# A decoder kernel on 8 cores: the second cross attention fed with raw rows, and its keys and the dense weights' halves made a stage earlier

## Chip, cores, metric

One Trainium2 chip, 8 of its cores, one launch. Each core works alone: there is no exchange between cores. The time is the device time in microseconds (us) of the slowest core. A core has TensorE (PE: matrix products and transposes, with PEld for its weight loads), VectorE (DVE), ScalarE (ACT), GpSimd (POOL) and SyncE (SP, which starts the transfers here). Engines run in parallel, each through its own list of instructions in order, and wait for each other on semaphores.

## What is computed

Two decoder layers on x (4 batches, 512 tokens, width 128): each is self attention, cross attention over a context of 77 tokens, and a mixture of experts, each with a layer norm ahead and a residual add behind. The stage that matters here is the cross attention of the second layer:

```
x = x + xattn(ctx, ctx, layernorm(x), mask)

# layernorm: (x - mean) / sqrt(var + 1e-5)
v = ctx.reshape(n, 77, 16, 8) @ Wv.T
k = ctx.reshape(n, 77, 16, 8) @ Wk.T
q = layernorm(x).reshape(n, lq, 16, 8) @ Wq.T
energy = where(mask == 0, -1e20, q . k)            # per head
attn = softmax(energy / sqrt(128))
out = (attn @ v).reshape(n, lq, 128) @ Wo.T + bo
```

Wq, Wk and Wv are 8x8 and shared by the 16 heads. The last stage (8 experts, two chosen per token) multiplies with `dense_1_w`, of which a high half (rounded) and a low half (what the rounding left) are both used.

## The kernel before, in words

`build` runs six stages: `stage_attention_0`, `stage_cross_attention_0` (called x0 below), `stage_experts_0`, `stage_attention_1` (a1), `stage_cross_attention_1` (x1), `stage_experts_1` (f1). Each stage is a block in which every engine has its own list, written by hand in the order in which it runs; at a block's end the engines meet, and only then does the next one start. Two cores share a batch: up to a1 both carry all four tiles of 128 tokens, from a1 on each carries two query tiles (`k.xq`, in the profile x_query).

`cross_attention` is the helper of x0 and x1 (x1: `masked`, two tiles, 16 heads; x0: four tiles, 8 heads). Its order in x1:

- DVE makes the row statistics and var + eps (L279 to L288), POOL raises it to -1/2 (`layernorm_pool`, L301), DVE writes the normalised rows z (L291), then the mask term `drop` (L1032) and the padded values (L1034).
- TensorE makes keys (L1165) and values (L1166) from the context, then 8 products with zeros that have no result (`keep_busy`, L257; 12 in x0), and then transposes z (L1240, L1243).
- ACT takes the keys out of PSUM (L1084), makes three high halves of the dense weights (L189), takes the transposed z out (L1116, L1118), and the queries (L1122) after their products (L1236).
- POOL spreads the keys over the heads' rows (`kb`, L1020), adds the output bias to x (L1022), and makes the eight low halves (L193), each behind its high half on ACT.
- A unit u is 128 tokens by 8 heads, four in all. Per unit TensorE puts the mask term (L1178) and the scores (L1185) into PSUM; DVE takes the maximum (L1046) and subtracts it (L1047) in two halves (`soften`); ACT does the exponential (L1091); TensorE transposes it (L1195), ACT copies that out (L1099), TensorE multiplies with the values (L1205), ACT copies (L1106), TensorE turns back (L1215), DVE divides by the sums (L1053, L1057); with both units of a tile done TensorE turns (L1225), ACT copies (L1113), TensorE projects (L1233), DVE adds (L1065).
- ACT's list has five more high halves in it, in three places (`meanwhile(1)`, `(2)`, `(3)`); the third, of two, stands ahead of `values_out(1)`, the copy L1106 of unit 1.

In a1 SP loads the dense weights in four transfers (L183). POOL clears query buffers and sets the padded values (L1739, L1746) and has nothing after that. TensorE opens a1 with 14 products with zeros, ahead of the transposes of z (L1954). In the first stage's end TensorE's last product is waited for by DVE's residual add (L766).

## Time and profile before

| | |
|---|---|
| median of 3 runs | 408.24 us (405.31 to 408.75) |
| the profiled execution's own time | 408.83 us |
| its span on the slowest core (core 5) | 407.1 us |
| spans of the eight cores | 402.3 to 407.1 us |
| busy on core 5: PE / DVE / ACT / POOL | 364.0 / 271.3 / 265.5 / 220.7 us |

The span runs from the first to the last instruction of a core; the device time stands 1.7 us over it. Starts are us from the span's start. A row of the timeline is a run of like instructions: start, time, engine, line, operation, what is written and read, the count, and in brackets how long the engine stood idle ahead of it and what ended that. PE's clock has two levels here, 2.4 GHz (1.00) and 1.2 GHz (0.50); the share granted is given by stretch.

### The profile page before, as it was taken

Reading aid. Unit: us, or ns where it says so; the run is one execution under the profiler, and the core shown is the slowest. Engines: PE = TensorE matmul, PEld = TensorE weight load, DVE = VectorE, ACT = ScalarE, POOL = GpSimd, SP = SyncE. Lnnn points to the kernel's source line nnn. Section 1 sums busy time; section 2 is a strip of 40 time slices with the busy share of each in tenths; the row PEclk is TensorE's granted clock in tenths of the full one; section 3 lists DMA queues with packets and bytes.
Section 4 is the critical chain, followed back from the end, with each engine's and each line's share of the span. In section 5 each row is a group of like instructions: output and inputs, shape, how many; then the busy total and the mean of one; then the engine's idle time right before and its main releaser. Section 6 shows DMA issues by size and latency. Waiting matters only on the chain. (4 is left out here: it accounts for less than half of the span.)

```text
span 407.1 us, 6717 instructions; the slowest of 8 cores (402.3 to 407.1 us)
## 1 busy us (share of the span) xinstructions
PE 364.0 (89%) x2146; PEld 247.4 (61%) x2146; DVE 271.3 (67%) x707; ACT 265.5 (65%) x568; POOL 220.7 (54%) x270
## 2 busy tenths in 40 slices
PE   8886799999889888999999999999877797988995
PEld 3665556665674536767777777755355564454795
DVE  3897687788217568598866666683578773735765
ACT  3797777887113727999889889862357674773552
POOL 4401988855207842589998888797220000880433
PEclk9998999999998989999999999999888989998599
DMA  6630000000000031622332331110540000000000
GB/s 144 133 86 2 1 2 0 2 2 0 2 0 2 2 101 46 162 76 60 101 103 65 92 105 37 42 53 0 180 129 2 0 2 0 2 2 0 1 2 13
DMA packets 28498, 17.86 MB, mean 44 GB/s; under 512 B 3560, under 2 KB 27568, under 8 KB 28464
## 3 DMA queue, kind: packets, MB, share of 16 engines
q1 hardware_dynamic: 28464, 17.44, 16.0%
q8 instruction: 17, 0.28, 0.4%
q14 instruction: 17, 0.14, 0.1%
HBM read 17.30 MB, written 0.13 MB: 43 GB/s over the span
## 5 line engine op out<-in xcount | busy, mean ns | idle before, releaser
L1589 ACT ACTIVATE f_act_h<-ps 128x512 f32<-128x512 f32 x80 | 47.3, 600 | 12.7 <-PE ps L251 10.2
L1605 DVE TENSOR_TENSOR f_hid<-f_act_h,ps 128x512 f32<-128x512 f32 x80 | 50.7, 677 | 4.0 <-PE ps L1484 4.0
L1452 POOL TENSOR_TENSOR f_hl<-f_hid,f_hh 128x512 fp32r<-128x512 f32 x39 | 50.9, 1308 | 2.6 <-ACT f_hh L1561 2.6
L1609 DVE TENSOR_TENSOR f_hl<-f_hid,f_hh 128x512 fp32r<-128x512 f32 x34 | 32.9, 967 | 26.8 <-ACT f_hh L1561 26.2
L1561 ACT ACTIVATE f_hh<-f_hid 128x512 fp32r<-128x512 f32 x73 | 46.0, 632 | 6.0 <-DVE f_hid L1605 6.0
L487 POOL TENSOR_SCALAR a_prob<-a_prob,a_rsum 128x130 f32<-128x130 f32 (+3 forms) x64 | 35.8, 576 | 17.0 <-DVE a_rsum L725 17.0
L1444 POOL TENSOR_TENSOR f_gl<-f_raw_g,f_gh 128x512 fp32r<-128x512 f32 x20 | 30.1, 1504 | 17.3 <-ACT f_gh L1545 17.2
L601 ACT ACTIVATE a_prob<-a_sc,a_nmax 128x130 f32<-128x130 f32 (+3 forms) x64 | 35.4, 556 | 6.2 <-DVE a_nmax L718 6.1
L301 POOL TENSOR_TENSOR ln_rstd<-ln_var_eps,mhalf 128x4 f32<-128x4 f32 (+1 forms) x6 | 5.5, 918 | 53.6 <-DVE ln_var_eps L288 51.9
L718 DVE CUSTOM_DVE_ANT_0 a_sc<-ps,a_bias 128x130 f32<-128x130 f32 (+3 forms) x64 | 28.1, 487 | 8.8 <-PE ps L840 5.4
L257 PE MATMUL ps<-nothing 128*128 128x512 bf16 x94 | 30.5, 488 | 3.8 <-PEq L1011 1.4
L249 PE MATMUL ps<-f_hh,f_dh 128*128 128x512 f32 x73 | 32.7, 448 | 0.0
L249 PE MATMUL ps<-f_xh,f_gh 128*128 128x512 f32 x80 | 32.4, 405 | 0.2 <-POOL f_gl L1444 0.2
L1448 POOL TENSOR_TENSOR f_dl<-f_raw_d,f_dh 128x512 fp32r<-128x512 f32 x20 | 27.9, 1397 | 7.1 <-ACT f_dh L1552 7.1
L250 PE MATMUL ps<-f_xh,f_gl 128*128 128x512 f32 x80 | 31.6, 395 | 0.0
L251 PE MATMUL ps<-f_xl,f_gh 128*128 128x512 f32 x80 | 31.6, 394 | 0.0
L732 DVE COPY a_pt<-ps 128x384 f32<-128x384 f32 (+1 forms) x40 | 22.3, 578 | 13.3 <-PE ps L849 13.3
L251 PE MATMUL ps<-f_hl,f_dh 128*128 128x512 f32 x73 | 28.8, 394 | 0.0
L250 PE MATMUL ps<-f_hh,f_dl 128*128 128x512 f32 x73 | 28.6, 391 | 0.0
L849 PE MATMUL ps<-ident,a_prob 128*128 128x128 f32 x160 | 23.0, 281 | 3.8 <-POOL a_prob L487 2.3
L849 PEld LDWEIGHTS ps<-ident,a_prob 128*128 128x128 f32 x160 | 17.2, 141 | 13.2 <-issue 6.3
L840 PE MATMUL ps<-a_kT,a_qT 64*128 64x130 f32 (+4 forms) x160 | 23.2, 413 | 1.3 <-DVE a_nmax L718 1.3
(336 smaller groups left out, 891.9 us busy)
## 6 DMA issues: line engine op xcount, KB each, us to landing
f_raw_g<-in_expert_gates SPq DMA_DIRECT2D x20, 256.0 KB, 3.5
f_raw_d<-in_expert_downs SPq DMA_DIRECT2D x20, 256.0 KB, 3.1
f_dense<-in_dense_pairs SPq DMA_DIRECT2D x4, 768.0 KB, 8.3
a_qn<-in_L_attn_w_q SPq DMA_DIRECT2D x1, 512.0 KB, 6.7
a_kn<-in_L_attn_w_kv SPq DMA_DIRECT2D x1, 512.0 KB, 8.8
a_vv<-in_L_attn_w_kv SPq DMA_DIRECT2D x1, 512.0 KB, 10.1
a_wo<-in_L_attn_w_out SPq DMA_DIRECT2D x1, 512.0 KB, 5.8
x_resid<-in_x SPq DMA_DIRECT2D x1, 256.0 KB, 3.5
```

Of the source, the lines that this page charges most:

```text
L249: pe.matmul(out, lh, rh, start=start, stop=False, skip_group_check=skip)
L250: pe.matmul(out, ll, rh, start=False, stop=False, skip_group_check=skip)
L251: return pe.matmul(out, lh, rl, start=False, stop=stop, skip_group_check=skip)
L257: pe.matmul(k.bank(bank), k.nothing[:], k.nothing[:].unsqueeze(1).to_broadcast([P, 4, P]), start=True, stop=True)
L487: last = pool.tensor_scalar(prob[:, g % 2, e, i, 0:keys(i)], prob[:, g % 2, e, i, 0:keys(i)], rsum[:, g % 2, e, i:i + 1], 0.0, ALU.mult, A ...
L601: act.activation(prob[:, g % 2, e, i, 0:keys(i)], sc[e][i][:], ACT.Exp, scale=-1.0, bias=nmax[:, g % 2, e, i:i + 1], accum_out=sums[:, g % ...
L849: last = pe.transpose(ps[:, bank, at:at + P], prob[:, h // 2 % 2, h % 2, i, NULLS + kt * P:NULLS + (kt + 1) * P], k.ident[:])
L1452: pool.tensor_tensor(hl[w % R][:], hid[w % R][:], hh[w % R][:].bitcast(F32), ALU.subtract).then_inc(s["hl_odd"], 1)
L1561: act.activation(hh[w % R][:], hid[w % R][:], ACT.Copy).then_inc(s["hh_done"], 1)
L1589: act.activation(act_h[w % RA][:], k.bank(HB[w % len(HB)]), ACT.Silu).then_inc(s["act_done"], 1)
L1605: v.tensor_tensor(hid[w % R][:], act_h[w % RA][:], k.bank(CB[w % len(CB)]), ALU.mult).then_inc(s["hid_done"], 1)
L1609: v.tensor_tensor(hl[w % R][:], hid[w % R][:], hh[w % R][:].bitcast(F32), ALU.subtract).then_inc(s["hl_even"], 1)
```

## The change

- a1's TensorE first makes two products into bank SB: `centre` times x1's query weights (`centre` is the identity less 1/128, made by POOL in x0), and x1's keys; then 13 products with zeros in place of 14. ACT copies both out (`wq_centred`, and the keys with their bias). POOL, after a1's own work, makes x1's `kb` and then, expert by expert, both halves of the dense weights (`split`), so that ACT makes none of them. Each of the four loads has a semaphore of its own.
- x1 transposes the raw rows of x instead of z. The mean goes out through the centred weights, and the reciprocal root (times the softmax's scale) is the exponential's per-row scale. The rows z are not written. DVE makes statistics, `drop`, values, and then `rsc` from the root. Keys, `kb` and the 8 products with zeros are gone from x1, as are its 8 high and 8 low halves.
- The first stage gets 4 products with zeros behind its last product; x0 has 7 instead of 12.

```diff
     def split(self, pool, done):
+        for n in range(self.LOADS):
+            pool.wait_ge(self.loaded[n], 16)
+            for e in range(n * self.PER_LOAD, (n + 1) * self.PER_LOAD):
+                pool.tensor_copy(self.high[:, e, :], self.raw[:, e, 0:self.UP]).then_inc(done, 1)
+                pool.wait_ge(done, 2 * e + 1)
+                pool.tensor_tensor(self.low[:, e, :], self.raw[:, e, 0:self.UP], self.high[:, e, :].bitcast(F32), ALU.subtract).then_inc(done, 1)
...
                 project(PAIRS - 1).then_inc(s["y_tok"], 1)
+                keep_busy(k, pe, 2, 4)
...
                 pool.wait_ge(k.z_ready, k.n_ln + 1)
+                if masked:
+                    pool.wait_ge(s["zTr"], 2)
+                else:
+                    pool.wait_ge(s["k_out"], 1)
+                    pool.tensor_tensor(kb[:], ...)
...
-                layernorm_vector(k, v, x, tiles, first=s["z_first"])
                 if masked:
+                    row_statistics(k, v, x, tiles)
                     v.tensor_scalar(drop[:], c.mraw[:], 0, -1.0e20, ALU.is_equal, ALU.mult).then_inc(s["drop_ready"], 1)
...
+                if masked:
+                    v.wait_ge(k.rstd_ready, k.n_ln + 1)
+                    v.tensor_scalar(rsc[:], k.rstd[:, 0:tiles], scale, None, ALU.mult).then_inc(k.z_ready, 1)
...
-                    act.activation(pr[u][:, part, :], sc[u % 2][:, part, :], ACT.Exp, scale=scale).then_inc(s["exp_done"], 1)
+                    if masked and n == 0:
+                        act.wait_ge(k.z_ready, k.n_ln + 1)
+                    act.activation(pr[u][:, part, :], sc[u % 2][:, part, :], ACT.Exp,
+                                   scale=rsc[:, u // U1:u // U1 + 1] if masked else scale).then_inc(s["exp_done"], 1)
...
-                meanwhile(1)
...
-                meanwhile(2)
...
-                meanwhile(3)
...
+                if masked:
+                    pe.transpose(ps[:, Z[0], 0:P], x[:, 0, :], k.ident[:]).then_inc(s["zTr"], 1)
+                    pe.transpose(ps[:, Z[1], 0:P], x[:, 1, :], k.ident[:]).then_inc(s["zTr"], 1)
+                else:
+                    pe.matmul(ps[:, K, 0:KC], c.wt[:, 1, :], c.ctxT[:], start=True, stop=True).then_inc(s["k_done"], 1)
...
-                keep_busy(k, pe, 0, 12 if tiles == NT else 8)
+                if not masked:
+                    keep_busy(k, pe, 0, 7)
...
+                pool.wait_ge(s["ctx_keys_out"], 1)
+                pool.tensor_tensor(k.kb1[:], ...).then_inc(k.keys_ready, 1)
+                k.dense.split(pool, s["dense_split"])
...
+                act.wait_ge(s["ctx_keys"], 1)
+                act.activation(k.wq_centred[:], ps[:, SB, 0:P], ACT.Copy)
+                act.activation(k.kT1[:], ps[:, SB, P:P + KC], ACT.Identity, bias=k.cross[1].bcol[:, 1:2]).then_inc(s["ctx_keys_out"], 1)
...
-                keep_busy(k, pe, PB, 14)
+                pe.matmul(ps[:, SB, 0:P], k.centre[:], k.cross[1].wt[:, 0, :], start=True, stop=True)
+                pe.matmul(ps[:, SB, P:P + KC], k.cross[1].wt[:, 1, :], k.cross[1].ctxT[:], start=True, stop=True).then_inc(s["ctx_keys"], 1)
+                keep_busy(k, pe, PB, 13)
```

(Where the diff shows "...", code is left out.) The order of instructions at two places. First TensorE at the start of x1, before the change; x_wt are weights, x_ctxT the context, ident the identity:

```order
L1165 MATMUL ps<-x_ctxT,x_wt 128x77
L1166 MATMUL ps<-x_wt,x_ctxT 77x128
L257 MATMUL ps<-nothing 128x512 x8
L1240 MATMUL ps<-ident,ln_out 128x128
L1243 MATMUL ps<-ident,ln_out 128x128
L1236 MATMUL ps<-x_zT,x_wt 128x128
L1178 MATMUL ps<-x_drop,ident_bf 128x4x77 x2
L1185 MATMUL ps<-x_kb,x_qT 128x4x77 x2
```

and the same place after it:

```order
L1182 MATMUL ps<-ident,x_query 128x128
L1183 MATMUL ps<-ident,x_query 128x128
L1186 MATMUL ps<-x_wt,x_ctxT 77x128
L1256 MATMUL ps<-x_zT,x_wq_centred 128x128
L1198 MATMUL ps<-x_drop,ident_bf 128x4x77 x2
L1205 MATMUL ps<-x_keys_by_head,x_qT 128x4x77 x2
```

The keys' product and the eight products with zeros are gone, and the transposes stand first and read the raw rows. Second, POOL in a1 and x1, before (f_wl are the low halves):

```order
L1746 MEMSET a_vpad 128x2048
L1730 UNCONDITIONAL_BRANCH
L107 ISA
L1012 UNCONDITIONAL_BRANCH
L301 TENSOR_TENSOR ln_rstd<-ln_var_eps,mhalf 128x2
L1020 TENSOR_TENSOR x_kb<-x_kT,x_local_mask 128x616
L1022 TENSOR_TENSOR x_query<-x_query,x_brow 128x256
L193 TENSOR_TENSOR f_wl<-f_dense,f_wh 128x512 x8
L325 MEMSET f_select 24x1024
```

and after, where the first three rows and the last pair are a1's; seven of the eight pairs of `split` are left out between the pieces:

```order
L1762 MEMSET a_vpad 128x2048
L1766 TENSOR_TENSOR x_keys_by_head<-x_keys,x_local_mask 128x616
L196 CAST f_wh<-f_dense 128x512
L198 TENSOR_TENSOR f_wl<-f_dense,f_wh 128x512
```

```order
L198 TENSOR_TENSOR f_wl<-f_dense,f_wh 128x512
L1746 UNCONDITIONAL_BRANCH
L112 ISA x2
L1025 UNCONDITIONAL_BRANCH
L312 TENSOR_TENSOR ln_rstd<-ln_var_eps,mhalf 128x2
L1039 TENSOR_TENSOR x_query<-x_query,x_brow 128x256
L336 MEMSET f_select 24x1024
```

The spread keys and both halves have moved ahead of the branch that ends a1.

## Rows read from the trace of the kernel before

**Rows 1.** Timeline of core 5, the start of x1 (columns: see above).
```profile
345.96 0.49 DVE L279 BATCH_NORM_STATS2 ln_stats<-x_query 128x6 f32<-128x128 f32 x2 [0.37 <-PEq L1730]
...
347.02 0.70 POOL L301 TENSOR_TENSOR ln_rstd<-ln_var_eps,mhalf 128x2 f32<-128x2 f32 x1 [49.32 <-DVE ln_var_eps L288]
...
348.17 0.32 PE L1240 MATMUL ps<-ident,ln_out 128*128 128x128 f32 x1
348.39 0.24 DVE L1032 TENSOR_SCALAR x_drop<-x_mraw 128x154 bf16<-128x154 int32 x1
...
348.52 0.28 ACT L1116 ACTIVATE x_zT<-ps 128x128 f32<-128x128 f32 x1 [0.22 <-PE ps L1240]
...
349.18 0.43 PE L1178 MATMUL ps<-x_drop,ident_bf 128*128 128x308 bf16 x2
349.38 0.37 ACT L1122 ACTIVATE x_qT<-ps,x_bcol 128x128 f32<-128x128 f32 x1 [0.32 <-PE ps L1236]
...
349.86 0.79 PE L1185 MATMUL ps<-x_kb,x_qT 64*128 64x308 f32 x4 [0.25 <-ACT x_qT L1122]
...
350.69 0.48 DVE L1046 TENSOR_REDUCE x_mx<-ps 128x4 f32<-128x308 f32 x1 [1.86 <-PE ps L1185]
```

**Rows 2.** Timeline of core 5, ACT's last high halves, and x1's end.
```profile
358.44 0.65 PE L1205 MATMUL ps<-x_pT,x_vpad 77*32 77x128 f32 x16
358.52 1.15 ACT L189 ACTIVATE f_wh<-f_dense 128x512 fp32r<-128x512 f32 x2
...
359.56 0.37 ACT L1106 ACTIVATE x_osb<-ps 128x256 f32<-128x256 f32 x1
...
366.54 0.29 DVE L1065 TENSOR_TENSOR x_query<-x_query,ps 128x128 f32<-128x128 f32 x1 [1.09 <-PE ps L1233]
...
367.22 0.49 DVE L279 BATCH_NORM_STATS2 ln_stats<-x_query 128x6 f32<-128x128 f32 x2 [0.39 <-PEq L1011]
```

**Rows 3.** Timeline of core 4, x1 with TensorE's clock at 0.50.
```profile
343.83 0.49 DVE L279 BATCH_NORM_STATS2 ln_stats<-x_query 128x6 f32<-128x128 f32 x2 [0.37 <-PEq L1730]
...
344.74 3.62 PE L257 MATMUL ps<-nothing 128*128 128x512 bf16 x8
...
350.96 0.48 DVE L1046 TENSOR_REDUCE x_mx<-ps 128x4 f32<-128x308 f32 x1 [4.26 <-PE ps L1185]
...
367.58 0.48 DVE L279 BATCH_NORM_STATS2 ln_stats<-x_query 128x6 f32<-128x128 f32 x2 [0.40 <-PEq L1011]
```

**Rows 4.** Windows of core 4: busy us by engine, TensorE's granted clock, DMA share, GB/s.
```profile
347.00:349.00 2.00, 1.85 (x7) 0.68 (x5) 0.00 (x0) 0.40 (x2) 2.00 (x3) 0.50 0.00 0
349.00:351.00 2.00, 1.81 (x9) 1.02 (x10) 0.04 (x1) 0.47 (x2) 2.00 (x3) 0.88 0.00 0
```

**Rows 5.** Timeline of core 5, the first stage's last add and the start of x0.
```profile
120.56 0.69 DVE L766 TENSOR_TENSOR x_resid<-x_resid,ps 128x512 f32<-128x512 f32 x1 [7.79 <-PE ps L878]
...
121.63 0.87 DVE L279 BATCH_NORM_STATS2 ln_stats<-x_resid 128x6 f32<-128x128 f32 x4 [0.38 <-PEq L447]
...
128.80 0.48 DVE L1046 TENSOR_REDUCE x_mx<-ps 128x4 f32<-128x308 f32 x1 [0.78 <-PE ps L1185]
```

**Rows 6.** Timeline of core 1, the start of x0.
```profile
121.91 0.87 DVE L279 BATCH_NORM_STATS2 ln_stats<-x_resid 128x6 f32<-128x128 f32 x4 [0.38 <-PEq L447]
...
128.22 0.46 DVE L1046 TENSOR_REDUCE x_mx<-ps 128x4 f32<-128x308 f32 x1
```

**Rows 7.** Timeline of core 5, POOL alone, a1 and x1.
```profile
295.90 1.80 POOL L1746 MEMSET a_vpad<- 128x2048 f32 x1
...
350.36 7.41 POOL L193 TENSOR_TENSOR f_wl<-f_dense,f_wh 128x512 fp32r<-128x512 f32 x6
```

**Rows 8.** The page, costliest groups: busy us, mean ns, then idle us before.
```profile
L1605 DVE TENSOR_TENSOR f_hid<-f_act_h,ps 128x512 f32<-128x512 f32 x80 | 50.7, 677 | 4.0 <-PE ps L1484 4.0
...
L1609 DVE TENSOR_TENSOR f_hl<-f_hid,f_hh 128x512 fp32r<-128x512 f32 x34 | 32.9, 967 | 26.8 <-ACT f_hh L1561 26.2
```

**Rows 9.** Timeline of core 5, a full-width softmax step of DVE in a1, POOL idle.
```profile
299.67 0.69 DVE L1785 CUSTOM_DVE_ANT_0 a_sc<-ps,a_mask 128x512 f32<-128x512 f32 x1
```

More of the change, by code:

```diff
@@ L176, in __init__ @@
         self.high, self.low = (sb(n, [P, NE1, self.UP], F32R) for n in ("wh", "wl"))
-        self.loaded = k.dense_loaded
-        self.high_out = None
+        self.loaded = [k.sem(f"f1_dense_loaded{n}") for n in range(self.LOADS)]
     def load(self, k, sp):
@@ L182, in load, with split @@
             experts = slice(n * self.PER_LOAD, (n + 1) * self.PER_LOAD)
-            sp.dma_start(self.raw[:, experts, :], k.dram["dense_pairs"][:, experts, :]).then_inc(self.loaded, 16)
-        sp.wait_ge(self.loaded, 16 * self.LOADS)
-    def make_high(self, act, experts):
-        for e in experts:
-            act.activation(self.high[:, e, :], self.raw[:, e, 0:self.UP], ACT.Copy).then_inc(self.high_out, 1)
-    def make_low(self, pool, e):
-        pool.wait_ge(self.high_out, e + 1)
-        pool.tensor_tensor(self.low[:, e, :], self.raw[:, e, 0:self.UP], self.high[:, e, :].bitcast(F32), ALU.subtract)
+            sp.dma_start(self.raw[:, experts, :], k.dram["dense_pairs"][:, experts, :]).then_inc(self.loaded[n], 16)
+        for n in range(self.LOADS):
+            sp.wait_ge(self.loaded[n], 16)
+    def split(self, pool, done):
+        for n in range(self.LOADS):
+            pool.wait_ge(self.loaded[n], 16)
[3 more added lines that the diff above has]
+                pool.tensor_tensor(self.low[:, e, :], self.raw[:, e, 0:self.UP], self.high[:, e, :].bitcast(F32), ALU.subtract).then_inc(done, 1)
 class CrossWeights:
@@ L270, in chain, with row_statistics @@
     return step
-def layernorm_vector(k, v, src, tiles=NT, first=None, twice=False):
+def row_statistics(k, v, src, tiles, twice=False):
     n = k.n_ln
@@ L288, in layernorm_vector @@
         v.tensor_scalar(k.ve[:, 0:tiles], k.mv[:, 0:tiles, 1], EPS, None, ALU.add).then_inc(k.var_ready, 1)
+def layernorm_vector(k, v, src, tiles=NT, first=None, twice=False):
+    n = k.n_ln
+    row_statistics(k, v, src, tiles, twice)
     v.wait_ge(k.rstd_ready, n + 1)
@@ L1181, in scores @@
                     if u == 0:
[L1182 removed]
+                        pe.wait_ge(k.keys_ready if masked else s["kb_done"], 1)
                     for a in range(2):
@@ L1235, in query @@
                 def query(g):
[L1236 to L1244 removed]
+                    pe.matmul(query_slot(g), k.wq_centred[:] if masked else c.wt[:, 0, :], of_tiles(zT, g), start=True, stop=True).then_inc(s["q_done"], 1)
+                if not masked:
+                    keep_busy(k, pe, 0, 7)
+                    pe.wait_ge(s["z_first"], 1)
+                    pe.transpose(ps[:, Z[0], 0:P], k.z[:, 0, :], k.ident[:]).then_inc(s["zTr"], 1)
+                    pe.wait_ge(k.z_ready, k.n_ln + 1)
+                    for t in range(1, tiles):
+                        last = pe.transpose(ps[:, Z[1], (t - 1) * P:t * P], k.z[:, t, :], k.ident[:])
+                    last.then_inc(s["zTr"], 1)
+                    pe.wait_ge(s["k_out"], 1)
                 pe.wait_ge(s["zT_out"], 1)
[L1246 removed]
                 query(0)
@@ L1302, in on_pool @@
         block_diagonal(k, k.cross[1], pool)
+        pool.tensor_scalar(k.centre[:], k.ident[:], -1.0 / P, 1.0, ALU.add, ALU.mult)
         constants.stack(k, pool)
```

50 lines of the change are left out of this document (20 added, 30 removed).

## The prediction

> **What bounds the kernel now.** I read the cores' spans first (the table above: 402.3 to 407.1 us, so the time is that of one unlucky core), then the timeline of the slowest core at the places that the change touches, and then the same places on other cores. Within a stage no engine is busy all the time; what ends a stage is a chain that hops between engines, and a stage can start only when the one before has ended on all of them. So a gain counts if it lies on such a chain.
>
> The chain at the start of x1 is in [rows 1]. The stage opens at 345.96. Statistics, the root on POOL (347.02, 0.70 long) and the normalised rows come first; TensorE transposes at 348.17, ACT takes that out at 348.52 and the queries at 349.38, the scores start at 349.86, and DVE takes the first maximum at 350.69, 4.73 us into the stage. From there DVE, ACT and TensorE work in a pipeline to the last add, which ends at 366.54 + 0.29 = 366.83 [rows 2]; the next stage opens at 367.22. On this core x1 is 367.22 - 345.96 = 21.26 us.
>
> The same stage on core 4 is another picture [rows 3]: it is 367.58 - 343.83 = 23.75 us, and the first maximum comes at 350.96, 7.13 us in. TensorE had the 0.50 clock there and left it only in the next two microseconds [rows 4]: its eight products with zeros took 3.62 us, 0.45 each, and stood ahead of the transposes, which were ready to go long before. All of the 2.4 us between the two cores arose ahead of the first maximum (7.13 - 4.73 = 2.40; 23.75 - 21.26 = 2.49). By the same pair of rows on each core, five of the eight show this stage at 23.7 us and three at 21.3; which core meets it changes from run to run, I take it.
>
> **The front of x1.** After the change TensorE transposes the raw rows at once. In [rows 1] the transpose started at 348.17; it now starts with the stage, at 345.96. Everything behind it keeps its distances: copy out 0.35 later (348.52 - 348.17), queries 0.86 after that, scores 0.48 after that, maximum 0.83 after that, so 345.96 + 2.52 = 348.48 in place of 350.69. That is 2.21 us. What else could be last there?
> - The mask term is needed by TensorE ahead of the first scores. DVE makes it after the statistics, which end before the root's start at 347.02; with its 0.24 it is there at 347.26 at the latest, and the mask product (0.43) still ends by 347.7, where the scores' own time would be 347.65. Worth 0.05 at most.
> - The keys are made a stage earlier. The values' product stays, and fits in the 0.5 us in which TensorE waits for ACT.
> - The root is done at 347.02 + 0.70 = 347.72, the scale a small DVE instruction later, and the first exponential wants it only after maximum and subtraction, past 349.4. A hidden wait. Queued behind it on DVE is the first maximum, at 348.48.
> - POOL adds the output bias when the transposes are done; the first add onto x comes at the stage's end.
>
> **ACT's high halves in x1.** Eight copies go. Three of them and the next three lie where ACT would wait for TensorE anyway; I count nothing for these. The last two (1.15 us at 358.52) stand ahead of the copy L1106, which started at 359.56 while its values were done at 358.44 + 0.65 = 359.09 [rows 2]. With 0.04 for the hand-over the copy comes 359.56 - 359.13 = 0.43 us sooner, and everything to the stage's end hangs on it through ACT's list. Bounds: 0 (if the transposes beside it are last) and 1.15. I take 0.43.
>
> So x1 loses 2.64 us on a core with the full clock: 21.26 becomes 18.6. With the low clock the products with zeros are no longer in the way. The three TensorE steps of the new chain, 0.35 + 0.5 + 0.8 = 1.65 us at most, double at worst; a part of each is hand-over, and I take 0.7. The first maximum is then at 2.52 + 0.7 = 3.2 in place of 7.13: 3.9 us, and 4.3 with ACT's term.
>
> **What moves into a1.** POOL has nothing there after its last memset, which ends at 295.90 + 1.80 = 297.70 [rows 7]. It now makes the spread keys, and eight pairs. A low half is 7.41 / 6 = 1.24 us [rows 7]. The copy that makes a high half on POOL has no row; the same memset at a quarter of its width gives 0.45 as the low end, the subtraction of two inputs 1.24 as the high one, and I take the latter, being an instruction on the same tile. Eight times 2.48 is 19.8, with 1.3 for the keys 21: POOL is done by about 319, and a1 ends past 345. There are 26 us of cover, and 5 more if the copies are quick. Waiting for the loads costs nothing that anyone waits for. ACT's two new copies stand in the time before its first copy of a1, in which it idles. TensorE gets two products of 128 and 77 columns in fp32 for one with zeros. By L1185 (616 such columns in 0.79) they are 0.26 us; a dummy at the low clock is 0.45 and half of it at the full one. The opening of a1 is therefore between 0 and 0.5 us longer where the low clock makes TensorE late, and I take 0.1.
>
> A1's softmax on DVE now runs beside POOL. A full-width step there is 0.69 us with POOL idle [rows 9]; in the experts' stage, where POOL subtracts all the time, L1605, with the same mix of one PSUM and one SBUF input at the same width, is 0.677 [rows 8]. L1609, with both inputs in SBUF, is 967 ns [rows 8]. So I count no slowing. The Trainium skill (GPSIMD Engine Reference, Specifications) says that GpSimd's SBUF interfaces are shared with VectorE and that instructions with two SBUF inputs or in a two-port mode contend. By that rule a1's steps go free too; only a copy between SBUF tiles would not, and a1's main loop has none.
>
> **The end of the first stage and x0.** Twelve products with zeros become four behind the last product of the first stage and seven in x0. On core 5, which had the 0.50 clock there, x0's first maximum was at 128.80 - 121.63 = 7.17 us, on core 1 with the full clock at 128.22 - 121.91 = 6.31 [rows 5, 6]. Five fewer at 0.45 each are 2.3 us less in TensorE's way, so the 0.86 are gained on a core like 5 and nothing on one like 1. By the same rows on each core three of eight are like 5. The four new ones run beside DVE's add of 0.69 (L766) [rows 5]: at full clock (half of 0.45) they take 0.9 us and end 0.2 after it. Cost between 0 and 0.9; I take 0.15. POOL's new instruction in x0 (`centre`, one tile) stands ahead of work that ends before the stage does: nothing.
>
> **The sum.** Core 5: 2.64 + 0.86 - 0.15 - 0.1 = 3.25 us. Its execution was 408.83 us, so 405.6; that one stood 0.59 over the median of the runs shown, so I give 405.0 for the median. A change of 1% is 4.1 us, and about the least that can be told from none here.
>
> **Rivals.**
> 1. *The slowest core is one with the low clock in x1.* Then the gain is 4.3 - 0.25 = 4.05, and 4.9 if it had it in x0 too: 403.3 to 404.2, say 403.7. For it: five of eight cores are so, and cores 1 and 7, both among them, come next behind core 5. Against: core 5, the slowest, was not. If it holds, x1's lengths over the cores draw together from 21.3 and 23.7 to about 18.6 and 19.4.
> 2. *The fillers cost their upper ends.* The new products in the first stage (0.9) and in a1 (0.5) both delay, nothing comes back in x0: 2.64 - 1.4 = 1.2 us, 407.0. For it: TensorE may reach a stage's end only when its last product is through. Against: DVE's add covers most.
> 3. *The clock stays low in x1 (slower).* The eight products with zeros are what brought it up. Core 4 paid 2.40 us in 4.73 us of work at 0.50, that is 0.51 per us. If the low level lasted for the remaining 16.1 us (350.69 to 366.83) too, that is 8.2 us more, against 2.6 gained and 0.25 lost: 408.24 + 5.8 = 414.1. It decides once more than 2.4 / 0.51 = 4.7 us of that rest stay low. Against: TensorE's real work at the low clock fills the first 5 us nearly as well as the fillers did. For: on core 4 it took the fillers to get up [rows 4]. The Trainium skill (TensorE: Matmul & The Clock Gate, Part 1) says the same: the throttled state is the default, and sustained activity releases it. By it alone, with nothing known of how dense the real work is, the time would be this rival's 414.1 or any part of the way to it.
> 4. *POOL and DVE contend in a1 (slower).* If DVE stretched like L1609 to L1605 (967 / 677, 43%) over POOL's 20 us, up to 8.6 us: 413. Two groups of rows speak against it.
>
> **Chances.** Forecast 0.50, rival 1 0.30, rival 2 0.14, rival 3 0.04, rival 4 0.02. Below 404.2 (faster by over 1%) are rival 1 and 0.08 of the forecast's spread: 0.38. Above 412.3 are rivals 3 and 4: 0.06. The rest, 0.56, is within 1%. The range, 401.9 to 407.7, takes in rivals 1 and 2 and the spread of the runs, which alone was 3.4 us over three.
>
> **What would show it.** Right: DVE's first maximum 2.5 us into x1 (3.2 with the low clock), x1 at 18.6 to 19.4 us, no high halves on ACT, POOL's pairs over by 325, a1 of unchanged length on cores with a like clock, and x0's first maximum 6.3 us in on every core. Wrong: x1's maximum waiting for the mask or the root; a clock of 0.50 past the first 6 us of x1; a1's softmax steps over 0.72; a gap over 0.6 us between DVE's last add in the first stage and x0.

## The result, and the profile after

The changed kernel takes 405.94 us (median), where the kernel before takes 408.2 in the same measurement: ratio 0.9961, 95% interval 0.9945 to 0.9976. It is faster by 0.4% (by the medians 2.3 us), inside the range and in the forecast's direction, but by less than the 3.2 us forecast. Executions in which one die of the chip was disturbed are left out of all means and ratios from here on.

Means over the executions whose cores are on record (40 of the kernel before, taken beside the experiments, and 19 of the changed one) say where the gain thinned out. The mean span of a core fell by 403.97 - 400.75 = 3.22 us. The slowest core stands 406.63 - 403.97 = 2.66 over that mean before and 404.01 - 400.75 = 3.26 after. The device time stands 1.72 over the slowest span before and 2.37 after, 0.64 more before rounding. 3.22 - 0.60 - 0.64 = 1.98, which is 408.36 - 406.38. The kernel before measured beside the changed one has a mean of 407.94, so some 0.4 us of the 1.98 is the difference between measurements, and the fall of a core's span may be as much less than 3.22.

One profiled execution of each, as the mean over the eight cores (a stage runs from the first statistics row to the next stage's):

| us | first stage | x0 | first experts | a1 | x1 | f1 |
|---|---|---|---|---|---|---|
| before | 118.22 | 23.31 | 142.85 | 55.55 | 22.80 | 37.64 |
| after | 118.00 | 23.04 | 143.05 | 55.69 | 20.38 | 36.25 |

x1 is 19.56 to 21.60 us long after the change. I had said 18.6 and 19.4. The timeline of the changed kernel on its slowest core, 7 (402.3 us), at x1's start and end; it answers to [rows 1] and [rows 3]:

```profile
343.94 0.42 DVE L1846 TENSOR_TENSOR x_query<-x_query,ps 128x256 f32<-128x256 f32 x1 [1.95 <-PE ps L2022]
...
344.74 0.49 DVE L284 BATCH_NORM_STATS2 ln_stats<-x_query 128x6 f32<-128x128 f32 x2 [0.37 <-PEq L1746]
344.74 0.45 PE L1182 MATMUL ps<-ident,x_query 128*128 128x128 f32 x1 [0.83 <-PEq L1746]
...
345.23 0.28 ACT L1139 ACTIVATE x_zT<-ps 128x128 f32<-128x128 f32 x1 [2.32 <-PE ps L1182]
...
346.39 0.37 ACT L1145 ACTIVATE x_qT<-ps,x_bcol 128x128 f32<-128x128 f32 x1 [0.67 <-PE ps L1256]
346.53 0.17 DVE L1056 TENSOR_SCALAR x_rsc<-ln_rstd 128x2 f32<-128x2 f32 x1 [0.37 <-POOL ln_rstd L312]
...
346.81 1.40 PE L1205 MATMUL ps<-x_keys_by_head,x_qT 64*128 64x308 f32 x4
...
348.25 0.48 DVE L1067 TENSOR_REDUCE x_mx<-ps 128x4 f32<-128x308 f32 x1 [1.56 <-PE ps L1205]
...
349.28 0.55 ACT L1113 ACTIVATE x_pr<-x_sc,x_rsc 128x308 f32<-128x308 f32 x1
...
366.34 0.48 DVE L284 BATCH_NORM_STATS2 ln_stats<-x_query 128x6 f32<-128x128 f32 x2 [0.39 <-PEq L1024]
```

The new chain is there: transposes with the stage, neither the mask nor the root waited for (`rsc` is done at 346.70, the first exponential starts at 349.28). The first maximum comes 348.25 - 344.74 = 3.51 us in. But the scores took 1.40, where they took 0.79 in [rows 1], and the windows of the same core say why (busy us, TensorE's granted clock, DMA share, GB/s):

```profile
341.00:343.00 2.00, 0.92 (x5) 1.00 0.00 0
343.00:345.00 2.00, 1.17 (x6) 0.57 0.00 0
345.00:347.00 2.00, 2.00 (x10) 0.50 0.00 0
...
351.00:353.00 2.00, 2.00 (x8) 0.50 0.00 0
353.00:355.00 2.00, 2.00 (x14) 0.87 0.00 0
```

TensorE was at the 1.2 GHz level until 353.5, 5.3 us past the first maximum. Core 0, the fastest, opened x1 at 2.4 GHz and lost it a microsecond later; windows and DVE's timeline of core 0, changed kernel:

```profile
341.50:342.50 1.00, 0.94 (x6) 1.00 0.00 0
342.50:345.50 3.00, 3.00 (x11) 0.50 0.03 5
345.50:349.00 3.50, 3.47 (x22) 0.94 0.00 0
```

```profile
341.52 0.49 DVE L284 BATCH_NORM_STATS2 ln_stats<-x_query 128x6 f32<-128x128 f32 x2 [0.38 <-PEq L1746]
...
344.77 0.48 DVE L1067 TENSOR_REDUCE x_mx<-ps 128x4 f32<-128x308 f32 x1 [1.30 <-PE ps L1205]
```

All eight cores have such a stretch in x1, some 3 to 9 us of it, and the first maximum is 3.24 to 3.52 us in on each. Before, three cores had none in x1.

POOL's work in a1 (changed kernel, core 7) answers to [rows 7], a softmax step of DVE beside it to [rows 9], and x0 and the end of the stage ahead of it to [rows 5]:

```profile
296.94 1.22 POOL L1766 TENSOR_TENSOR x_keys_by_head<-x_keys,x_local_mask 128x616 f32<-128x616 f32 x1
298.11 0.61 POOL L196 CAST f_wh<-f_dense 128x512 fp32r<-128x512 f32 x1
298.80 1.28 POOL L198 TENSOR_TENSOR f_wl<-f_dense,f_wh 128x512 fp32r<-128x512 f32 x1
...
312.18 1.27 POOL L198 TENSOR_TENSOR f_wl<-f_dense,f_wh 128x512 fp32r<-128x512 f32 x1
```

```profile
299.21 0.69 DVE L1807 CUSTOM_DVE_ANT_0 a_sc<-ps,a_mask 128x512 f32<-128x512 f32 x1
```

```profile
120.58 0.69 DVE L777 TENSOR_TENSOR x_resid<-x_resid,ps 128x512 f32<-128x512 f32 x1 [7.79 <-PE ps L889]
121.83 0.87 DVE L284 BATCH_NORM_STATS2 ln_stats<-x_resid 128x6 f32<-128x128 f32 x4 [0.56 <-PEq L458]
...
128.13 0.46 DVE L1067 TENSOR_REDUCE x_mx<-ps 128x4 f32<-128x308 f32 x1
```

POOL is done at 313.45, DVE's step is 0.69 as in [rows 9]. The stage ahead of x0 ends 121.83 - 120.58 = 1.25 after the add's start instead of 1.07 (1.24 or 1.25 on all eight cores, 1.06 or 1.07 before), and x0's first maximum is 6.30 us in.

### The profile page after: what moved, and what is told of

Same layout as the page of the kernel before. It is cut to its first block and busy times, and to the rows that moved or that the text cites. A ratio compares the mean times of both kernels' runs of the same rounds, so it can differ in the third digit from the quotient of the medians.

```text
span 402.3 us, 6706 instructions; the slowest of 8 cores (396.3 to 402.3 us)
## 1 busy us (share of the span) xinstructions
PE 359.9 (89%) x2138; PEld 244.4 (61%) x2138; DVE 272.8 (68%) x706; ACT 261.4 (65%) x561; POOL 226.2 (56%) x279
## 3 DMA queue, kind: packets, MB, share of 16 engines
q1 hardware_dynamic: 28464, 17.44, 16.1%
## 5 line engine op out<-in xcount | busy, mean ns | idle before, releaser
L743 DVE COPY a_pt<-ps 128x384 f32<-128x384 f32 (+1 forms) x40 | 22.2, 576 | 13.3 <-PE ps L860 13.3
L262 PE MATMUL ps<-nothing 128*128 128x512 bf16 x84 | 26.7, 478 | 2.7 <-PEq L1024 1.4
L851 PE MATMUL ps<-a_kT,a_qT 64*128 64x130 f32 (+4 forms) x160 | 25.0, 438 | 0.6 <-DVE a_nmax L729 0.6
```

Source lines behind the costliest of these rows:

```text
L262: pe.matmul(k.bank(bank), k.nothing[:], k.nothing[:].unsqueeze(1).to_broadcast([P, 4, P]), start=True, stop=True)
```

## The experiments

All in one table first. The time is the mean, the ratio is against the kernel before in the same measurement, x1 and f1 are means over the cores of the profiled execution, "outside" is the device time less the slowest span.

| kernel | runs | time | ratio, interval | x1 | f1 | outside |
|---|---|---|---|---|---|---|
| before | 40 | 408.36 | | 22.80 | 37.64 | 1.72 |
| changed | 19 | 406.38 | 0.9961 [0.9945, 0.9976] | 20.38 | 36.25 | 2.37 |
| e1 old x0 fillers | 10 | 406.79 | 0.9963 [0.9947, 0.9979] | 20.64 | 36.53 | 2.37 |
| e2 constant scale | 6 | 406.05 | 0.994 [0.992, 0.996] | 20.08 | 36.43 | 2.38 |
| e3 before, no x1 fillers | 7 | 410.05 | 1.0037 [1.002, 1.0055] | 23.75 | 36.02 | 1.72 |
| e4 a1's tail filled | 5 | 405.55 | 0.9923 [0.9902, 0.9944] | 18.82 | 37.67 | 2.37 |
| e5 before, split in a1 | 6 | 408.63 | 0.9999 [0.9972, 1.0027] | 22.64 | 37.24 | 1.70 |
| e6 = e4, halves back in x1 | 2 | 405.19 | 0.9926 [0.9895, 0.9957] | 20.44 | | 2.15 |
| e7 one semaphore | 4 | 405.45 | 0.9933 [0.9912, 0.9954] | 20.29 | 36.01 | 2.42 |
| e8 = e4, x1's tail filled | 2 | 403.61 | 0.9889 [0.9835, 0.9942] | 19.35 | 36.10 | 2.41 |
| e9 = e8, two at the end | 3 | 403.80 | 0.9883 [0.9815, 0.9951] | 18.91 | 36.20 | 2.33 |
| e10 before, e9's fillers | 8 | 406.51 | 0.995 [0.991, 0.9991] | 21.38 | 35.67 | 1.71 |
| e11 changed, normalised rows | 6 | 408.19 | 0.9989 [0.9953, 1.0025] | 22.12 | 36.79 | 1.96 |
| e12 = e9, f1 filled | 2 | 402.92 | 0.9859 [0.9791, 0.9928] | 18.93 | 35.24 | 2.42 |

(e6's x1 is that of cores 0 and 1, which alone of its profiled execution had the full clock throughout x1.) A filler is a product with zeros (`keep_busy`). The theory after the result was that the loss lies in TensorE's clock in x1's front, in a dearer exponential, and in x0's part being smaller than thought.

**e1: x0's part undone.**

```diff
-                keep_busy(k, pe, 2, 4)
...
-                    keep_busy(k, pe, 0, 7)
+                    keep_busy(k, pe, 0, 12)
```

> The changed kernel with one part undone: no products with zeros behind the first stage's last product, and 12 instead of 7 in x0. The changed kernel's median was 405.9 us, 2.3 under the kernel before. Theory A (the gain was lost in x1, to TensorE's clock): this part matters little, x0's length is 22.9 us on cores at full clock and 23.8 on those that opened it at 0.50, and the time is 0 to 0.9 us over the changed kernel. Theory B (the four products delay the first stage's end): the gap between the first stage's last add and x0 shrinks by 0.2 to 0.9 us and the time falls under the changed kernel by as much.

x0 went back to a mean of 23.54 us, with four cores at 23.8, where the changed kernel has 23.04; the core mean was 401.66 against 400.75. So this part is worth about half a microsecond to a core by the stage, and up to 0.9 by the span, but the ratios, 0.9963 and 0.9961, don't tell the two kernels apart. Without the four fillers x0 opened 1.07 or 1.08 us behind the last add's start on all eight cores, so they cost 0.18; the length of the whole stage ahead of x0 (118.20 against 118.00) varies by more than that.

**e2: the exponential's scale a constant.** The root is left out of x1's softmax.

```diff
-                                   scale=rsc[:, u // U1:u // U1 + 1] if masked else scale)
+                                   scale=scale)
```

> The changed kernel with x1's exponential given the constant scale again; this leaves out the layer norm's reciprocal root in x1, all else stays. Theory A (clock): the exponential's operand is not what costs; x1 stays within 0.2 us of the changed kernel's 19.6 to 21.6. Theory C (a scale read per row makes each of the eight exponentials 0.09 us longer, 0.54 for 0.45, and they lie on ACT's chain): each is 0.45 again and x1 is up to 0.7 us shorter.

Groups of costliest instructions on core 0 (busy us, mean ns, idle before), first the changed kernel, then e2, where one group holds x0's and x1's exponentials:

```profile
L1113 ACT ACTIVATE x_pr<-x_sc,x_rsc 128x308 f32<-128x308 f32 x8 | 4.4, 545 | 0.3 <-DVE x_sc L1068 0.3
L1113 ACT ACTIVATE x_pr<-x_sc 128x308 f32<-128x308 f32 x8 | 3.6, 455 | 0.4 <-DVE x_sc L1068 0.4
```

```profile
L1113 ACT ACTIVATE x_pr<-x_sc 128x308 f32<-128x308 f32 x16 | 7.3, 454 | 1.1 <-DVE x_sc L1068 1.1
```

A scale per row makes this exponential 90 ns longer. The Trainium skill (ScalarE: Activation LUTs, What ACT_TABLE_LOAD costs) has it that each per-partition pointer operand of an activation adds some 93 ns; the rows agree with 90. What it costs on the path is read from the first maximum to the stage's end. With the full clock throughout that is 361.94 - 345.63 = 16.31 us (core 0 of e4, below), and 361.08 - 344.77 = 16.31 in the changed kernel's core 0 too, whose clock came back 1.1 us behind the maximum. In e2's core 0, whose clock came back with the first maximum, it is 16.12 (timeline of DVE, e2, core 0):

```profile
347.70 0.48 DVE L1067 TENSOR_REDUCE x_mx<-ps 128x4 f32<-128x308 f32 x1 [1.53 <-PE ps L1205]
...
363.82 0.49 DVE L284 BATCH_NORM_STATS2 ln_stats<-x_query 128x6 f32<-128x128 f32 x2 [0.39 <-PEq L1024]
```

So 0.19 us of the eight times 0.09 lie on the path.

**e3: the kernel before without x1's eight fillers.**

```diff
-                keep_busy(k, pe, 0, 12 if tiles == NT else 8)
+                if tiles == NT:
+                    keep_busy(k, pe, 0, 12)
```

> The kernel before, with x1's eight products with zeros taken out and nothing else. Theory A (they are what held or brought up the clock): the granted clock in x1 is 0.50 for more of the stage than the five and a half to six us of before, on every core; the first maximum comes 0 to 2 us sooner on cores that open x1 at 0.50 (nothing in the way) and later on the others, and x1 ends at 22 to 24 us on all of them. Rival D (the clock follows TensorE's real work alone, the fillers are only in the way): x1 is 21.3 to 22 us on every core and the time falls by 1 to 2 us.

All eight cores fell to 0.50 in x1, four of them for more than 12 us (windows of core 4):

```profile
343.00:345.00 2.00, 1.16 (x6) 0.94 0.00 0
...
349.00:351.00 2.00, 2.00 (x8) 0.50 0.03 8
...
355.00:357.00 2.00, 2.00 (x9) 0.50 0.00 0
357.00:359.00 2.00, 2.00 (x11) 0.64 0.00 0
```

The first maximum came earlier than on most cores before (5.73 us in, against 7.0 to 7.2), x1 was yet longer (22.25 to 24.77, mean 23.75 against 22.80), and the kernel is slower. The eight products with zeros stood in the way of the transposes and paid for themselves by the clock. That is the mechanism of my third rival, shown by itself. The Trainium skill (TensorE: Matmul & The Clock Gate, Part 1) says that the throttled level is the default and that activity releases it; the windows agree on the fall, which came in the thin stretch between two stages. On the release the measurement says less: TensorE's own products ran on end from 349 to 357 here, and the level still was 1.2 GHz.

**e4: the changed kernel, a1's tail filled.** Ten fillers in places where TensorE waits.

```diff
                 values(G - 1)
+                keep_busy(k, pe, PB, 2)
                 to_tokens(G - 1)
+                keep_busy(k, pe, PB, 2)
...
                 last.then_inc(s["oscTr"], 1)
+                keep_busy(k, pe, PB, 2)
...
                 last.then_inc(s["y_done"], 1)
+                keep_busy(k, pe, PB, 4)
```

> The changed kernel with ten products with zeros in a1's tail, in the places where TensorE waits for ACT or DVE: two after the last values, two after the last turn, two after the transposes of the output, four behind the last product. Theory A (clock, set by how idle TensorE was ahead of x1 and in its front): fewer cores open x1 at 0.50 and x1 falls towards 18.6 to 19.0 us where the clock stays full; the fillers cost a1 0 to 0.4 us. Time 1 to 2 us under the changed kernel. Rival: the clock falls in x1's own front whatever stood ahead of it; x1 stays at 19.6 to 21.6 and the time is 0 to 0.4 over the changed kernel.

Windows (TensorE) and timeline (DVE, and TensorE's weight load for the mask term) of e4's core 0:

```profile
341.00:343.00 2.00, 1.72 (x9) 1.00 0.00 0
343.00:345.00 2.00, 1.76 (x10) 1.00 0.00 0
```

```profile
341.94 0.42 DVE L1846 TENSOR_TENSOR x_query<-x_query,ps 128x256 f32<-128x256 f32 x1 [1.72 <-PE ps L2025]
343.18 0.49 DVE L284 BATCH_NORM_STATS2 ln_stats<-x_query 128x6 f32<-128x128 f32 x2 [0.82 <-PEq L1746]
...
344.35 0.11 PEld L1198 LDWEIGHTS ps<-x_drop,ident_bf 128*128 128x128 bf16 x2 [0.21 <-DVE x_drop L1048]
...
345.63 0.48 DVE L1067 TENSOR_REDUCE x_mx<-ps 128x4 f32<-128x308 f32 x1 [0.49 <-PE ps L1205]
...
361.94 0.49 DVE L284 BATCH_NORM_STATS2 ln_stats<-x_query 128x6 f32<-128x128 f32 x2 [0.39 <-PEq L1024]
```

TensorE was busy for 1.72 of the two microseconds in which core 7 above was busy for 0.92 (for 1.83 at the same distance ahead of x1), and the clock stayed at 1.00 through x1 on all eight cores. The first maximum is 2.45 us in (I had 2.52), x1 is 18.76 to 18.89 (I had 18.6). TensorE waited 0.21 us for the mask term here and then 0.33 us for the queries, so the mask cost nothing. The last four fillers are not free: x1 opens 343.18 - 341.94 = 1.24 behind a1's add, where it is 0.80 without them (344.74 - 343.94 in the changed kernel). And f1 took 37.67 on the mean instead of 36.25, so that the time fell by 0.8 us only: TensorE's clock was at 0.50 for some 6 to 14 us of f1 on six of the cores. The low stretch had moved from x1 into f1.

**e5: the kernel before with the split in a1, and nothing else of the change.** Neither half is made in x1, POOL makes both in a1, with a semaphore for each load.

```diff
-    cross_attention(k, k.cross[1], k.xq, NQ, float(D) ** -0.5, False, on_pool=on_pool, on_scalar=on_scalar)
+    cross_attention(k, k.cross[1], k.xq, NQ, float(D) ** -0.5, False, on_pool=on_pool)
...
+                k.dense.split(pool, s["dense_split"])
```

> The kernel before with one part of the change alone: the dense weights' halves are both made by POOL in a1 (eight copies and eight subtractions), so x1 has no high halves on ACT; the eight products with zeros, the keys and the normalised rows stay in x1 as before. Theory A (my forecast's term): x1 gets 0.43 us shorter on cores with a like clock (before: 21.25 with full clock, 23.7 at 0.50, mean 22.80), the mean over the cores is 22.4, a1 stays at 55.55, the time is 407.8 (before 408.2). Rival B, POOL and DVE contend in a1: a1 grows by a micro-second or more, up to 8.6, and the time lies at 409 to 416. Rival C, the copies of ACT had cover and cost nothing: x1 as before, time as before. And on the 0.65 us that the changed kernel has outside its longest span over the kernel before (2.37 against 1.73): if that comes with the split and its four semaphores, it is 2.4 here; if it comes with the rest of the change, 1.7.

DVE on core 2 of e5, with the full clock throughout x1:

```profile
342.82 0.49 DVE L278 BATCH_NORM_STATS2 ln_stats<-x_query 128x6 f32<-128x128 f32 x2 [0.38 <-PEq L1722]
...
347.54 0.48 DVE L1045 TENSOR_REDUCE x_mx<-ps 128x4 f32<-128x308 f32 x1 [1.86 <-PE ps L1184]
...
363.66 0.49 DVE L278 BATCH_NORM_STATS2 ln_stats<-x_query 128x6 f32<-128x128 f32 x2 [0.40 <-PEq L1010]
```

x1 is 20.84 there against 21.25: 0.41, with the first maximum 4.72 us in as before. The term of 0.43 was right, by this one core, and a1 did not grow (mean 55.23). The mean over the cores, 22.64 for 22.80, says little, as it hangs on how many cores met the low clock. In the time it doesn't show, 408.63 against 408.36: half a microsecond is under what this comparison can see.

**e6: e4 with the halves back where the kernel before had them** (eight `make_high` on ACT at four places in x1, `make_low` on POOL).

```diff
+    cross_attention(k, k.cross[1], k.xq, NQ, float(D) ** -0.5, False, on_pool=on_pool, on_scalar=on_scalar)
...
-                k.dense.split(pool, s["dense_split"])
```

> The kernel of the run with ten products with zeros in a1's tail, and the dense weights' halves put back to where the kernel before had them: eight high halves on ACT in x1 at its four places, low halves on POOL in x1. All cores then have the full clock through x1, so ACT's halves are weighed without the clock. Theory A (my forecast's 0.43): x1 is 19.25 us instead of the 18.82 of that run. Lower bound 0: x1 18.8, the copies lie in waits. Upper bound: all of the last two (1.15) counts, 20.0; more than that would say that the three ahead of the queries also lie on the path now that the transposes start at once (three copies of 0.57 are 1.7 us, of which the first 0.35 + 0.5 us are in ACT's wait or not). Time 406.0 to 407.2, against 405.6 for that run.

ACT on core 0 of e6, where x1 opened at 343.48:

```profile
343.45 1.67 ACT L195 ACTIVATE f_wh<-f_dense 128x512 fp32r<-128x512 f32 x3 [2.02 <-PEq L1764]
345.03 0.26 ACT L1143 ACTIVATE x_zT<-ps 128x128 f32<-128x128 f32 x1
```

Its x1 is 20.44 against e4's 18.76, above even the upper bound of what I expected. 1.19 of that comes ahead of the first maximum (3.64 against 2.45): with the new front the three high halves that had lain in a wait stand ahead of the first copy. The other 0.49 is the old term: the copy of unit 1's values (L1106 in the kernel before) comes 9.05 us behind the first maximum where it comes 8.55 in e4, while the exponential ahead of it is at 7.57 in both. So the two parts of the change need each other: the split is worth 0.41 alone, 1.68 beside the raw rows.

**e7: one semaphore for the four loads.**

```diff
-        self.loaded = [k.sem(f"f1_dense_loaded{n}") for n in range(self.LOADS)]
+        self.loaded = k.sem("f1_dense_loaded")
```

> The changed kernel, with one semaphore for the four loads of the dense weights in place of four; POOL waits for all four ahead of its first copy. Theory A: POOL has 26 us of cover, so nothing moves in any stage: x1 20.4 mean, a1 55.7, span as in the changed kernel. Theory B on the time outside the span: it is the extra semaphores' clearing, and goes from 2.37 back to 1.73, the time then being 405.3 against 405.9. Rival C: it does not depend on them, 2.37 stays, time 405.9.

Stages as in the changed kernel, 2.42 us outside the span. The extra semaphores are not what the device time lost there. (405.45 against 406.38 is no effect of theirs: four runs, and the core mean is 400.82 against 400.75.)

**e8 and e9: both tails filled.** e8 adds to e4 fillers in x1's tail:

```diff
                 if tiles == U:
                     turn(2)
+                if masked:
+                    keep_busy(k, pe, 3, 2)
                 to_tokens(3)
                 project(tiles - 2)
+                if masked:
+                    keep_busy(k, pe, 3, 1)
                 turn(tiles - 1)
+                if masked:
+                    keep_busy(k, pe, 3, 2)
                 project(tiles - 1)
+                if masked:
+                    keep_busy(k, pe, 3, 4)
```

> The kernel with ten products with zeros in a1's tail, and nine more in the waits of x1's tail (two behind the values of unit 3, one behind the first tile's projection, two behind the last turn, four behind the last projection). Theory A: what f1 gave back in the run without them (f1 mean 37.67, 35.25 to 39.93 over the cores, against 36.25 in the changed kernel) is TensorE's clock at f1's opening, low because x1's tail is thin in TensorE's work. Then f1 comes to 35.3 to 35.6 on all cores, x1 stays at 18.8 to 19.0, and the time is 403.3 to 404.0, faster than both kernels. Rival B, the length of f1 is set by something later (the clock inside f1's own routing part, where TensorE waits for DVE): f1 stays at 36 to 38, x1 at 18.9, the time at 405.5. Rival C, the products at x1's end delay its last add or the stage's end: x1 19.5 or more, time 406 or more.

f1 came to 35.2 us on six cores and 38.7 on two, the time to 403.61. Of rival C something came true: x1 was 19.33. The end of x1 on core 1 of e8:

```profile
361.01 1.03 PE L262 MATMUL ps<-nothing 128*128 128x512 bf16 x4
361.21 0.29 DVE L1086 TENSOR_TENSOR x_query<-x_query,ps 128x128 f32<-128x128 f32 x1 [1.08 <-PE ps L1253]
362.46 0.29 DVE L284 BATCH_NORM_STATS2 ln_stats<-x_query 128x6 f32<-128x128 f32 x1 [0.96 <-PEq L1024]
```

The add is done at 361.50, the fillers at 362.04, and f1 opens 0.42 behind them. e9 has two there instead of four:

```diff
-                    keep_busy(k, pe, 3, 4)
+                    keep_busy(k, pe, 3, 2)
```

> The kernel with fillers (products with zeros) in both tails, with two behind x1's last projection in place of four. In the run with four, they began at 361.00 and took 1.03, the last add was done at 361.49, and f1 opened at 362.45, 0.96 behind it, where it is 0.40 without them. Theory A: two end at 361.52, with the add, so x1 is 18.8 to 18.9 instead of 19.33, and f1 stays as in the run with four (35.2 on most cores, 38.7 on some): the time is 0.4 to 0.5 us lower, about 403.2. Rival B: with two less the clock falls at f1's opening as in the run with none in x1's tail (f1 mean 37.67): x1 18.8, f1 36.5 to 37.7, the time 404 to 405.5.

```profile
361.36 0.59 PE L262 MATMUL ps<-nothing 128*128 128x512 bf16 x2
361.56 0.29 DVE L1086 TENSOR_TENSOR x_query<-x_query,ps 128x128 f32<-128x128 f32 x1 [1.08 <-PE ps L1253]
...
362.38 0.49 DVE L284 BATCH_NORM_STATS2 ln_stats<-x_query 128x6 f32<-128x128 f32 x2 [0.53 <-PEq L1024]
```

(e9, core 1.) The fillers end at 361.95, 0.10 behind the add; x1 is 18.9, f1 35.2 on five cores and 37.2 to 38.8 on three. The stage is 0.44 shorter; the time, 403.80, can't tell it from e8's with so few runs.

**e10: the kernel before with e9's fillers**, so that the change is weighed at full clock. The edits are those of e4 and e9, on the kernel before.

> The kernel before, its x1 unchanged (eight products with zeros, normalised rows, halves on ACT), with the same ten fillers in a1's tail and seven in x1's tail as the run with two at the end. All cores should then have the full clock through x1, so the change is weighed without the clock. Theory A (my forecast's terms): x1 is 21.25 on all eight cores, the first maximum 4.72 us in, against 18.85 and 2.45 with the change: 2.4 us (forecast 2.64, less 8 x 0.09 that the exponential's per-row scale costs ACT). The core mean is 402.0 or less (before 403.8), the time 405.5 to 406. Rival B: x1 falls to 0.50 on some cores in spite of them, x1 23.7 there; then the fillers of a1's tail do their work only together with the new front. Outside its longest span it has 1.7 us.

x1 is 21.37 to 21.39 on all eight cores (before it was 21.25 or 23.7), its first maximum 4.72 us in. Against e9's 18.91 and 2.45 the change takes 2.47 us out of x1, and 406.51 - 403.80 = 2.7 us out of the time. 406.51 is within 0.2 us of the changed kernel's: ten and seven fillers in the two tails, with none of the change, give the kernel before about as much as the whole change did (ratios 0.995 and 0.9961, with intervals that overlap). The core means make a square: 403.97 before, 401.75 with the fillers, 400.75 with the change, 398.91 with both. By them the change is worth 3.2 us without the fillers and 2.8 with them, the fillers 2.2 and 1.8; the differences between measurements, some 0.4 us, are as large as the one between 3.2 and 2.8.

**e11: the changed kernel with normalised rows in x1** (and the eight fillers, plain query weights, constant scale).

```diff
-                    row_statistics(k, v, x, tiles)
+                layernorm_vector(k, v, x, tiles, first=s["z_first"])
...
-                    pe.transpose(ps[:, Z[0], 0:P], x[:, 0, :], k.ident[:]).then_inc(s["zTr"], 1)
...
+                keep_busy(k, pe, 0, 8 if masked else 7)
```

> The changed kernel with one part undone: x1 transposes the normalised rows, behind eight products with zeros, with the plain query weights and a constant scale for the exponential, as before; the keys and the dense weights' halves stay in a1, the x0 fillers as changed. Theory A: the raw rows are what the change is worth. x1 is then as in the run of the kernel before with the split alone: 20.84 where the clock is full, 22.2 to 23.3 where it falls, mean 22.6, against 20.38 in the changed kernel; the time is 407.3 to 408. Rival B, the moved keys and halves carry a larger share: x1 mean under 22, time under 407. Time outside the longest span: if 2.37, it comes with the keys made in a1 (or `centre`); if 1.7, with the raw rows' part.

x1 was 20.80 on the cores with the full clock (DVE, core 0, which opened at 343.08) and 22.2 to 22.9 on the others, the time 408.19:

```profile
347.75 0.48 DVE L1062 TENSOR_REDUCE x_mx<-ps 128x4 f32<-128x308 f32 x1 [1.81 <-PE ps L1195]
...
363.88 0.49 DVE L284 BATCH_NORM_STATS2 ln_stats<-x_query 128x6 f32<-128x128 f32 x2 [0.39 <-PEq L1024]
```

Theory A holds in the main: of the 2.42 us by which the change shortened x1 on the mean, 1.74 go with the raw rows and 0.68 stay without them, and in the time nothing is left that can be told from none. At full clock the raw rows are worth 20.80 - 18.76 = 2.04, and the keys and halves moved 21.25 - 20.80 = 0.45. The mean of 22.12 was below theory A's 22.6; two cores had the full clock throughout x1, where e5 had one. Outside the span it has 1.96, neither of the two values expected.

**e12: e9 with four more fillers in f1**, one behind the value product of unit 1, three between gate and value of unit 2.

```diff
+                    if w == 2:
+                        keep_busy(k, pe, YB, 3)
...
+                    if w == 1:
+                        keep_busy(k, pe, YB, 1)
```

> The kernel with two at the end, and four more products with zeros in f1: one behind the value product of unit 1 (TensorE idles 0.21 us there) and three between the gate and the value product of unit 2 (0.72 us idle). Theory A: the drop that two of eight cores show 8 to 18 us into f1 (0.50, f1 38.7 instead of 35.2) comes from this thin place, and goes: f1 35.2 to 35.4 on all cores, the slowest span under 401, the time 401.5 to 402.5. Rival B: the drop does not hang on it: f1 still 38.7 on some cores, time as in the run with two at the end. Rival C: the three delay the chain of units (they end 0.05 to 0.3 us after the wait does): f1 35.5 to 35.8 on all cores.

f1 is 35.19 to 35.29 on all eight cores. Windows of core 1 in e8, whose clock fell in f1, and then of core 1 in e12:

```profile
370.00:372.00 2.00, 1.34 (x9) 0.94 0.00 0
372.00:380.00 8.00, 8.00 (x32) 0.50 0.01 2
```

```profile
372.00:380.00 8.00, 7.55 (x51) 1.00 0.00 0
```

At 402.92 us (402.61 and 403.22) it is the fastest of all: 1.4% below the kernel before, and 3.5 us below the changed one. With two runs the interval is wide, 0.979 to 0.993, but f1 is short on every core. The time was 0.4 to 1.4 above theory A's, for the spans outside x1 and f1 were as ever.

## Why the prediction was right or wrong

- **The front of x1.** Right as a chain, at full clock: 2.45 us to the first maximum instead of the 2.52 that I had (e4), and 4.72 - 2.45 = 2.27 for the term of 2.21. The root was not waited for, and the wait for the mask cost nothing.
- **The clock of x1's front, the step that failed.** I took it that a core that met the full clock before would meet it after, and that the new chain at the low clock costs 0.7 and nothing behind the first maximum. All eight cores had a low stretch. The first maximum was 3.40 us in on the mean, where my terms give (3 x 2.52 + 5 x 3.2) / 8 = 2.95; and behind it the stage took 20.38 - 3.40 = 16.98, where they give 16.1. The removed eight products had stood in for dense work (e3). My "TensorE's real work at the low clock fills the first 5 us nearly as well as the fillers did" did not hold on core 7, where TensorE's real work ran on end from 345 to 353 and stayed at 0.50; on core 0 the clock was back by 346. What decides between the two isn't shown.
- **Rival 3** came true in part. On core 7 the low level lasted 5.3 us past the first maximum, past my bound of 4.7, and x1 was yet 2.1 us shorter than on core 4 before. The bound was wrong since the price was: 21.60 - 3.51 = 18.09 behind the first maximum, against 16.31 at full clock, is 1.78 for 5.3 us, 0.34 per us and not 0.51. I had taken the 0.51 from a front in which the eight products with zeros stood: they took 3.62 us on core 4 and 1.89 on core 2, at full clock, so 1.7 of the 2.40 was their own stretching.
- **ACT's high halves.** 0.41 measured for 0.43 (e5), and 0.49 beside the raw rows (e6).
- **The exponential's per-row scale** I had priced at nothing. It costs 0.09 each and 0.19 on the path (e2); with it, 16.1 becomes 16.3.
- **x0 and the stage ahead.** The first maximum of x0 came at 6.3 as forecast; x0's mean fell by 0.27 for 0.32 forecast (0.86 on three of eight cores), and the four fillers cost 0.18 for 0.15, so rival 2's 0.9 is out. One price was overlooked: on three cores of e4 and one of e2 x0 was 24.3 us long, with the clock at 0.50 for some 3 us from 127 or 128 on, and the first maximum at 6.50 to 6.63. No core of a kernel with twelve fillers in x0 has such a stretch there.
- **a1.** No contention: 0.69 per step, a1 at 55.69 against 55.55 (forecast 0.1 longer, which can't be seen where single cores lie between 54.1 and 57.5). POOL's copies took 0.61, in my bounds of 0.45 and 1.24, and it was done some 5 us sooner than the value I took. Rival 4 is out.
- **Rival 1** described the shape and had it better than the forecast did: before, x1 was 21.3 or 23.7; after, all cores pay for the low clock. It had the time wrong, as they do not draw together at 18.6 to 19.4.
- **f1** I had left alone. In the profiled executions it was 1.39 shorter on the mean, about what x1 fell short by (1.3 of the 3.68 that my terms give a mean core), and so the core mean came out at 3.22 near the 3.25 of my sum for core 5. That is two misses that cancel, and so luck. f1 is 35.2 us on a core whose clock stays full (e12), and everything over it in this kernel is time at 0.50. It is not the change as such that makes it less: f1 is 36.01 to 36.53 in three more kernels with the change and bare tails (e1, e2, e7), but 36.02 in e3 too, which has none of the change, and 37.67 in e4, which has all of it and the full clock through x1. It goes with where TensorE's low stretches fall, and what places them isn't shown. In these two executions the core mean fell by 3.8, against 3.22 over all.
- **Outside the cores' mean, the step by which the time missed.** My sum carried the gain of one core over to the device time whole. The rest of the miss, 1.2 us, lies in two terms that it didn't have: 0.64 of device time outside the span and 0.60 by which the slowest core stands further above the mean. I had held the first constant at 1.7. It is 1.70 to 1.72 in every kernel built on the one before (e3, e5, e10), 1.96 with keys and split moved but normalised rows (e11), 2.15 with raw rows but the halves in x1 (e6), and 2.33 to 2.42 in all others. So it is neither the split alone, nor the four semaphores (e7), nor fillers, nor the scale (e2); it comes in pieces with what is put together, and its cause stays open. The second is partly which runs were drawn: six of the changed kernel's 19 have one core at a span of 405.5 to 407.2.

## What to carry to other kernels

Before removing products that have no result, look at what TensorE's clock does in the stage in which they stand, and at the thin tail of the stage ahead: fillers that lie in front of real work can be moved into waits where they delay nothing, and here this gave about as much as the change did. Fillers behind a stage's last product count as part of the stage: let them end with the last add. And look at the stage behind: a low stretch that is kept out of one stage can turn up in the next (e4). When a chain's front is shortened, what had cover in its wait (here three copies on ACT) lies on the path afterwards, so price both parts together. And forecast the slowest core's time with a term for what lies between the mean core and the device time; a gain in one stage is thinned there.

## What was not expected of the hardware

- With TensorE busy for 0.92 of two microseconds at a1's end the clock fell to 1.2 GHz on core 7 (0.57 granted in the next two); with 1.72 and 1.76 busy it stayed at 2.4 GHz through x1 on all eight cores of e4. After a fall, eight microseconds of its own products on end (345 to 353) did not yet bring it back on core 7, while on core 0 it was back by 346; on four cores of e3 it was low for more than twelve.
- An exponential of 128 x 308 with a scale per row took 545 ns, with a constant scale 455.
- The stretch between a stage's end and the next one's start counts TensorE's fillers: f1 opened 0.42 us behind the last filler in e8, whatever DVE had finished.
- The same program text in other combinations stood 1.70 to 2.42 us of device time outside its longest span, steady to 0.12 us within a kernel.
